# Decoder layer in split precision: the context is loaded transposed by element-wise DMAs instead of being transposed on TensorE

## The chip, the cores and the metric

The kernel runs on one core of a Trainium2 chip. The metric is the device time in microseconds (us), the median of several executions. The core has TensorE (PE, matrix products and transposes into the PSUM banks), VectorE (DVE), ScalarE (ACT), GpSimd (POOL) and SyncE (SP), each with its own instruction queue. Sixteen DMA engines move data between HBM and on-chip memory. DMAs are issued as instructions of SP's or ScalarE's queue.

## What is computed

x and ctx have 16 sequences of 128 tokens by 256 features. The layer adds three branches: attention with 16 heads of 128, a long convolution in which the context is key and value, and a linear layer with binarised weights.

```python
x = x + attn(layernorm(x), w_qkv, w_o)          # 16 heads of 128, softmax over keys, column sums weigh v
# convolution: head_dim 8, 16 channels; k_ = v_ = ctx, q_ = layernorm(x)
kv = jnp.einsum('bhil,bhjl->bijhl', k_, v_)
y = irfft(rfft(kv, n=2 * L) * rfft(ssm_kernel, n=2 * L))[..., :L]
out = jnp.einsum('bijhl,bhil->bjhl', y + kv * D, q_)
x = x + out
x = x + jnp.einsum('bsi,oi->bso', layernorm(x), bw) + bias
```

In the second branch the axis L of the convolution is the feature axis (256), and the 128 tokens are split into 16 channels of 8. The products of the context with itself therefore need features on partitions: that is why the context is needed transposed.

## The kernel before

The 16 sequences are worked through in GROUPS = 4 groups of NB = 4. Within a group a loop over 16 heads t = 0 to 15 carries the attention: projections of q and k (`project_qk`), the scores of the head before, the projection of v, the output product of head t-3 and the column sums of head t-2. Products are made in three passes of split values (hi and lo). One head takes some 7 us on TensorE. What belongs to the other two branches is put between these steps by tables that name (head, place): `OWN`, `SPILL`, `FORMER` and `OWN_LAST`. All of it goes through one PSUM bank, `bank_x`: TensorE writes it (`write_bank`, counted by `x_written`), ScalarE or VectorE reads it (`read_bank`, counted by `x_read`), and `bank_turn` tells the count that belongs to a use.

The context takes this way. SP loads `ctx_sb` as it lies in HBM, tokens on partitions, one DMA of 512 KB a group (lines 379 and 389). At heads 7 and 8, place 0 (after the q projection), TensorE turns one 128-feature chunk c for all four sequences by four transposes with the identity (`transpose_chunk`, L1094), and ScalarE copies the bank to `ctx_T`, which is laid out [chunk, channel, sequence, 8] (L607). GpSimd makes the 36 distinct pair products of every channel's 8 tokens in four quarters q (`products`, L461): eight instructions a quarter, one for each distance d, over both chunks. `products` 0 stands in GpSimd's queue at head 11, `products` 1 at 12, `products` 2 at 14, and `products` 3 at the start of the next group. `kv_ready` counts them. The convolutions (`convolve`, L1253 to L1255) wait for `kv_ready`; the first of a group stands at (12, 2).

Other work that is queued near by: in the first group GpSimd also splits the q and k weights of every head (`split_head`, L434 and L437), one head after another in the same queue, and SP loads and stores all weights; in later groups SP only brings the split weights of a head back (`load_split`, L317, two DMAs of 256 KB a head). ScalarE's queue has, for each head, the evictions of q and k (L543), the exponentials (L551), the evictions of v (`save_v`, L564) and the hi parts of probabilities and values (L559, L569).

Of the kernel before, what the change touches and what calls it, by code (L numbers as in the profile page):

```python
# [25 lines left out]
ALU = mybir.AluOpType  # L26
# [4 lines left out]
def decoder_layer(nc, x, ctx_in, w_qkv, w_o, ssm, skip, w_lin, bias, out):  # L31
# [20 lines left out]

    OWN = {(7, 0): ("ctx", 0), (8, 0): ("ctx", 1)}
    for h, at in enumerate([(12, 2), (12, 3), (13, 1), (14, 2), (14, 3), (15, 0), (15, 1), (15, 3)]):
        OWN[at] = ("conv", h)

# [1 line left out]
    FORMER = {**SPILL, (5, 0): ("ln2", 0), (5, 2): ("ln2", 1), (9, 3): ("back", 0), (11, 3): ("back", 1),  # L60
              (13, 0): ("ln3", 0), (13, 2): ("ln3", 1), (13, 3): ("lin", 0), (14, 1): ("lin", 1)}
    LATE = 10
    OWN_LAST = {(7, 0): ("ctx", 0), (8, 0): ("ctx", 1)}
    for h, at in enumerate([(12, 2), (12, 3), (13, 1), (14, 0), (14, 2), (14, 3), (15, 0), (15, 1), (15, 2), (15, 3)]):
        OWN_LAST[at] = ("conv", h)
    USES = {"first": {**OWN, (6, 2): ("lin_w", 0)}, "middle": {**OWN, **FORMER}, "last": {**OWN_LAST, **FORMER}}
# [22 lines left out]
    with ctx:  # L89
# [40 lines left out]
        vals_hi = sb("vals_hi", [TOK], FR)  # L130
        vals_lo = sb("vals_lo", [TOK], FR)

        ctx_T = sb("ctx_T", [KC, CH, NB, CI])
        KV, PRODUCTS = 2 * KC * QH * NB * TRI, CI * 2 * KC * CH * CI
        shared = sb("shared", [KV + 4 * KC * 2 * HD])
        kv_mem = shared[:, 0:KV]
# [162 lines left out]
        def _(sp):  # L299
# [67 lines left out]
            def group(kind, g, last):  # L367
                for h in range(2, HEADS):
                    if kind == "first":
                        load_raw(h)  # L370
                        keep_head(h - 2)
                    elif not (last and h in HALVES):
                        load_split(g, h)
                    if kind == "first" and h % 2 == 1 and h // 2 + 1 < PAIRS:
                        load_prep(h // 2 + 1)
                    if kind == "first" and h in (4, 6, 8):
                        toeplitz_part(h // 2 - 2)
                    if h == 5 and kind == "first":
                        sp.dma_start(ctx_sb[:, :, :], ctx_dram[0]).then_inc(ctx_loaded, 16)
                    if h == 12 and kind == "first":  # L380
                        sp.dma_start(bias_sb[:, :], bias.rearrange("(a n) -> a n", a=1).partition_broadcast(P)
                                     ).then_inc(y_free, 16)
                        sp.dma_start(x2[:, :, :], x_dram[0]).then_inc(x2_loaded, 16)
                    if h == (5 if kind == "first" else 2) and not last:
                        sp.wait_ge(xT_ready, 2 * g + 2)
                        load_x(g + 1)
                    if h == 10 and not last:
                        sp.wait_ge(x_written, bank_turn(kind, g, ("ctx", 1)))
                        sp.dma_start(ctx_sb[:, :, :], ctx_dram[g + 1]).then_inc(ctx_loaded, 16)
                if kind == "first":  # L390
                    keep_head(HEADS - 2)
                    keep_head(HEADS - 1)
                    for stored in w_stored:
                        sp.wait_ge(stored, 16 * HEADS)
                if last:
                    for h in (10, 11, 12, 14, 15):
                        load_pair(h)
                if not last:
                    load_split(g + 1, 0)
                    load_split(g + 1, 1)  # L400
                if kind != "first":
                    sp.wait_ge(y_biased, 2 * g)
                    sp.wait_ge(ln_ready[2], 2 * g)
                    sp.dma_start(x2[:, :, :], x_dram[g]).then_inc(x2_loaded, 16)
                    store_y(kind, g)
# [18 lines left out]
        def _(pool):  # L424
# [20 lines left out]
            def products(kind, g, q):  # L445

                if q < 2:
                    pool.wait_ge(x_read, bank_turn(kind, g, ("ctx", 1)))
                    if q == 0 and kind != "first":
                        pool.wait_ge(mix_ready, 2 * g)  # L450
                elif q == 2:
                    pool.wait_ge(x_written, bank_turn(kind, g, ("conv", QH - 1)))
                elif kind == "tail":
                    pool.wait_ge(x_written, bank_turn("last", LAST, ("conv", 2 * QH - 1)))
                else:
                    pool.wait_ge(x_written, bank_turn(kind, g, ("late", CH // 2)) - 1)
                for d in range(CI):
                    k_i = ctx_T[:, :, q * QH:(q + 1) * QH, :, 0:CI - d].rearrange("p c h b i -> p c (h b) i")
                    k_j = ctx_T[:, :, q * QH:(q + 1) * QH, :, d:CI].rearrange("p c h b i -> p c (h b) i")
                    o = kv[:, q % 2, :, :, :, DIAG[d]:DIAG[d] + CI - d].rearrange("p c h b t -> p c (h b) t")  # L460
                    last = nc.gpsimd.tensor_tensor(o, k_i, k_j, ALU.mult)  # L461
                last.then_inc(kv_ready, 1)

            def add_bias(kind, g, s):
# [65 lines left out]
        def _(act):  # L530
# [40 lines left out]
            def prep_high(p):  # L571
# [3 lines left out]
                                     ACT.Copy).then_inc(prep_hi_ready, 1)  # L575
                nc.scalar.activation(wo_hi[:, 2 * p:2 * p + 2], wo_sb[:, p % 2], ACT.Copy).then_inc(prep_hi_ready, 1)

            def read_bank(kind, g, at):

                what, n = USES[kind].get(at, ("", 0))  # L580
                b_h_i = bank_x[:, :].rearrange("p (b h i) -> p b h i", b=NB, h=CH)
                if what == "ctx":
                    after(act, kv_ready, 4 * g)
                    o, i = ctx_T[:, n].rearrange("p h b i -> p b h i"), b_h_i
                elif what in ("conv", "late"):
                    if n == 0 and kind != "first":
                        act.wait_ge(gated_ready, 2 * g)
                    o = conv[:, :, :, n].rearrange("p b c t -> p c b t")
                    i = bank_x[:, 0:KC * NB * TRI].rearrange("p (c b t) -> p c b t", c=KC, b=NB)
                elif what == "lin_w":  # L590
                    o, i = lin_hi[:, :, :].rearrange("p c n -> p (c n)"), bank_x[:, :]
                elif what == "ln2":
                    half = ln2_T[:, 2 * n:2 * n + 2].rearrange("p b c h i -> p (b c) h i")
                    half_bank = bank_x[:, :].rearrange("p (b c h i) -> p (b c) h i", b=2, c=KC, h=CH)
                    act.wait_ge(x_written, bank_turn(kind, g, (what, n)))
                    nc.scalar.activation(half[:, :, :, 0:CI], half_bank, ACT.Copy)
                    o, i = half[:, :, :, CI:WRAP], half_bank[:, :, :, 0:WRAP - CI]
                elif what == "ln3":
                    o, i = ln3_hi[:, :, 2 * n * P:(2 * n + 2) * P], bank_x[:, :].rearrange("p (c t) -> p c t", c=KC)
                else:  # L600
                    return
                if what != "ln2":
                    act.wait_ge(x_written, bank_turn(kind, g, (what, n)))
                if what in ("lin_w", "ln3"):
                    nc.scalar.activation(o, i, ACT.Copy).then_inc(x_hi_ready, 1)
                else:
                    nc.scalar.activation(o, i, ACT.Copy).then_inc(x_read, 1)  # L607

            def group(kind, g, last):
                for t in range(HEADS):  # L610
# [13 lines left out]
                    save_v(g, t)  # L624
                    if kind == "first" and t == 0:
                        prep_high(1)
                    if kind == "first" and t % 2 == 1 and t // 2 + 2 < PAIRS:
                        prep_high(t // 2 + 2)
                    if t == HEADS - 1 and last:
# [454 lines left out]
        def _(pe):  # L1084
# [3 lines left out]
                nc.tensor.matmul(out_, a_hi, b_lo, start=False, stop=False)  # L1088
                return nc.tensor.matmul(out_, a_lo, b_hi, start=False, stop=stop)  # L1089

            def transpose_chunk(o, src, c):

                for b in range(NB):
                    last = nc.tensor.transpose(o[:, b * P:(b + 1) * P], src[:, b, c * P:(c + 1) * P], ident[:, :])  # L1094
                return last

            def transpose_half(s, by_tile=False, o=bank_x):

                for c in range(KC):
# [173 lines left out]
            def write_bank(kind, g, at):  # L1273
# [6 lines left out]
                if what == "ln2":  # L1280
                    pe.wait_ge(ln_ready[1], 2 * (g - 1) + n + 1)
                    last = transpose_half(n, True)
                elif what == "ctx":
                    pe.wait_ge(ctx_loaded, 16 * g + 16)
                    last = transpose_chunk(bank_x, ctx_sb, n)
                elif what == "back":
                    pe.wait_ge(mix_ready, 2 * (g - 1) + n + 1)
                    last = back_to_tokens(range(2 * n, 2 * n + 2))
                elif what == "ln3":
                    pe.wait_ge(ln_ready[2], 2 * (g - 1) + n + 1)  # L1290
                    last = transpose_half(n)
                elif what == "lin":
                    last = linear(n)
                elif what in ("conv", "late"):
                    if kind == "first" and n == 0:
                        pe.wait_ge(toeplitz_loaded, 16)
                    last = convolve(g - 1 if what == "late" else g, n)
                else:
                    last = transpose_lin()
# [144 lines left out]
```

## Time and profile before

| | us |
|---|---|
| median of 3 runs | 550.8 (550.7 to 550.82) |
| the profiled execution, its own time | 550.96 |
| its span in the profile | 549.2 |
| PE busy | 542.5 (99%) |
| ScalarE busy | 331.6 (60%) |
| GpSimd busy | 133.3 (24%) |
| DMA queue q1, share of 16 engines' span | 32.0% |

The span is what the profile covers; 1.8 us of the execution lie outside it. Busy times are sums over an engine's instructions; matmuls are pipelined, so PE's busy time is not its minimum. Times in the timelines count from the start of the span. A DMA's data travels as packets, and the DMA view counts them, their bytes and the share of the time of the 16 engines that they took. Issue instructions of DMAs are shown as SPq.

### The profile page before, as it was taken

The page shows a single profiled execution, that of the slowest core. Times are in us where ns is not written, and L with a number is a line of the kernel's source. Part 1 is how long each engine was busy: PE and PEld are TensorE (multiplying, and loading weights), DVE is VectorE, ACT ScalarE, POOL GpSimd, SP SyncE. Part 2 cuts the span into 40 slices and gives each one's busy share as a digit, 9 for nine tenths or more (in the row PEclk, how much of TensorE's full clock was granted, in tenths as well). Part 3 has the DMA queues.
Part 4 walks back from the last instruction along what each step waited for, and adds up shares of the span by engine and source line. Part 5 has one row for each costly group of instructions (what it writes and reads, how often), then busy time and mean ns, then how long its engine had stood idle before and what let it go on. Part 6 is the DMA issues. An engine that isn't in the chain of part 4 may idle for free.

```text
span 549.2 us, 9828 instructions
## 1 busy us (share of the span) xinstructions
PE 542.5 (99%) x3457; PEld 487.3 (89%) x3457; DVE 386.6 (70%) x722; ACT 331.6 (60%) x972; POOL 133.3 (24%) x199
## 2 busy tenths in 40 slices
PE   8999999999999999999999999999999999999997
PEld 6888888898888888889888888899988889999996
DVE  5688666664767888654486899764457788863787
ACT  3777666666656665556566665655665666555623
POOL 4543385242110003523020002612201000352201
PEclk9999999999999999999999999999999999999999
DMA  7999473213122232116112232123212214225001
GB/s 244 287 341 353 140 217 137 78 38 116 40 78 77 99 95 77 40 39 192 64 53 78 77 116 78 38 78 115 78 40 78 76 39 145 89 78 154 0 2 39
DMA packets 46562, 57.70 MB, mean 105 GB/s; under 512 B 3473, under 2 KB 31537, under 8 KB 46385
## 3 DMA queue, kind: packets, MB, share of 16 engines
q1 hardware_dynamic: 46512, 57.07, 32.0%
q8 instruction: 28, 0.46, 0.4%
q14 instruction: 22, 0.17, 0.1%
HBM read 46.55 MB, written 12.61 MB: 108 GB/s over the span
## 4 chain that ended last, share of the span: by engine, by line
PE 92%; DVE 4%; ACT 2%; issue 1%; DMA 1%; POOL 0%; DVEq 0%; ACTq 0%
PE bank_s L1175 10%; PE bank_q L1089 5%; PE bank_v L1089 5%; PE bank_q L1087 5%; PE bank_o L1087 5%; PE bank_o L1089 5%; PE bank_v L1087 5%; PE bank_q L1088 5%; PE bank_o L1088 5%; PE bank_v L1088 5%; PE bank_k L1087 5%; PE bank_k L1089 5%; PE bank_k L1088 5%; PE bank_x L1253 3%; PE bank_c L1184 3%; PE bank_c L1186 3%
## 5 line engine op out<-in xcount | busy, mean ns | idle before, releaser
L461 POOL TENSOR_TENSOR shared<-ctx_T 128x256 f32<-128x256 f32 (+7 forms) x128 | 67.5, 562 | 230.4 <-DVE ln L813 161.6
L551 ACT ACTIVATE probs<-bank_s,neg_max 128x128 f32<-128x128 f32 x256 | 90.7, 369 | 53.7 <-DVE neg_max L758 53.6
L782 DVE TENSOR_TENSOR v_sb<-bank_c,v_sb 128x512 f32<-128x512 f32 x64 | 44.2, 691 | 61.3 <-PE bank_c L1186 60.1
L774 DVE TENSOR_TENSOR probs_lo<-probs,probs_hi 128x512 fp32r<-128x512 f32 x64 | 50.6, 790 | 35.3 <-ACT probs_hi L559 35.1
L1087 PE MATMUL bank_o<-wo_hi,vals_hi 128*128 128x256 f32 x252 | 71.1, 282 | 0.0
L1089 PE MATMUL bank_o<-wo_hi,vals_lo 128*128 128x256 f32 x252 | 70.6, 280 | 0.0
L1088 PE MATMUL bank_o<-wo_lo,vals_hi 128*128 128x256 f32 x252 | 70.6, 280 | 0.0
L569 ACT ACTIVATE vals_hi<-v_sb 128x512 fp32r<-128x512 f32 x63 | 39.7, 630 | 48.4 <-DVE v_sb L782 48.4
L1175 PEld LDWEIGHTS bank_s<-arena 128*128 128x128 f32 x512 | 65.3, 191 | 3.0
L1175 PE MATMUL bank_s<-arena 128*128 128x128 f32 x512 | 67.4, 274 | 0.0
L758 DVE TENSOR_REDUCE neg_max<-bank_s 128x4 f32<-128x512 f32 x64 | 44.1, 689 | 30.6 <-PE bank_s L1175 29.7
L1087 PE MATMUL bank_v<-xT_hi,wv_hi 128*128 128x512 f32 (+1 forms) x140 | 57.7, 412 | 0.0
L1087 PE MATMUL bank_q<-xT_hi,w_hi 128*128 128x512 f32 (+1 forms) x142 | 55.3, 390 | 0.1
L607 ACT ACTIVATE conv<-bank_x 128x288 f32<-128x288 f32 x58 | 23.9, 412 | 51.5 <-PE bank_x L1255 48.4
L1087 PE MATMUL bank_k<-xT_hi,w_hi 128*128 128x512 f32 (+1 forms) x142 | 54.2, 382 | 0.0
L1089 PE MATMUL bank_q<-xT_hi,w_lo 128*128 128x512 f32 (+1 forms) x142 | 52.9, 372 | 0.0
L551 ACT ACTIVATION_READ_ACCUMULATOR probs<-bank_s,neg_max 128x1 f32 x256 | 52.7, 206 | 0.0
L1088 PE MATMUL bank_q<-xT_lo,w_hi 128*128 128x512 f32 (+1 forms) x142 | 52.7, 371 | 0.0
L1089 PE MATMUL bank_k<-xT_hi,w_lo 128*128 128x512 f32 (+1 forms) x142 | 52.5, 370 | 0.0
L1089 PE MATMUL bank_v<-xT_hi,wv_lo 128*128 128x512 f32 (+1 forms) x140 | 52.5, 375 | 0.0
L1088 PE MATMUL bank_k<-xT_lo,w_hi 128*128 128x512 f32 (+1 forms) x142 | 52.4, 369 | 0.0
L1088 PE MATMUL bank_v<-xT_lo,wv_hi 128*128 128x512 f32 (+1 forms) x140 | 52.1, 372 | 0.0
(214 smaller groups left out, 1271.6 us busy)
## 6 DMA issues: line engine op xcount, KB each, us to landing
w_hi<-split_weights SPq DMA_DIRECT2D x52, 256.0 KB, 2.6
w_lo<-split_weights SPq DMA_DIRECT2D x52, 256.0 KB, 2.9
w_raw<-in_L_attn_w_qkv SPq DMA_DIRECT2D x32, 128.0 KB, 3.5
split_weights<-w_hi SPq DMA_DIRECT2D x16, 256.0 KB, 2.9
split_weights<-w_lo SPq DMA_DIRECT2D x16, 256.0 KB, 4.1
arena<-in_x SPq DMA_DIRECT2D x8, 256.0 KB, 4.2
shared<-in_L_attn_w_qkv SPq DMA_DIRECT2D x8, 256.0 KB, 4.1
shared<-in_L_attn_w_o SPq DMA_DIRECT2D x8, 256.0 KB, 4.8
```

The source lines that it names most:

```text
L461: last = nc.gpsimd.tensor_tensor(o, k_i, k_j, ALU.mult)
L551: last = nc.scalar.activation(probs[:, b], bank_s[:, b * SEQ:(b + 1) * SEQ], ACT.Exp, bias=neg_max[:, h % 2, b:b + 1], accum_out=row_sum[: ...
L569: nc.scalar.activation(vals_hi[:, :], v_sb[:, h % VBUF], ACT.Copy).then_inc(vals_hi_ready, 1)
L607: nc.scalar.activation(o, i, ACT.Copy).then_inc(x_read, 1)
L758: nc.vector.tensor_reduce(out=neg_max[:, h % 2], in_=bank_s[:, :].rearrange("p (b k) -> p b k", b=NB), op=ALU.max, axis=AX.X, negate=True) ...
L774: nc.vector.tensor_tensor(probs_lo[:, h % 2], probs[:, :, :], probs_hi[:, h % 2].bitcast(F32), ALU.subtract).then_inc(probs_lo_ready, 1)
L782: nc.vector.tensor_tensor(v, bank_c[:, :], v, ALU.mult).then_inc(vals_ready, 1)
L1087: nc.tensor.matmul(out_, a_hi, b_hi, start=start, stop=False)
L1088: nc.tensor.matmul(out_, a_hi, b_lo, start=False, stop=False)
L1089: return nc.tensor.matmul(out_, a_lo, b_hi, start=False, stop=stop)
L1175: last = nc.tensor.matmul(bank_s[:, s], qk[:, 0, r, s], qk[:, 1, r, s], start=True, stop=True)
L1184: nc.tensor.matmul(bank_c[:, :], ones, probs_hi[:, h % 2].rearrange("p b k -> p (b k)"), start=True, stop=False)
```

## The change

`ctx_T` gets the layout [chunk, sequence, 128 tokens]. It is filled by 8 DMAs a group, one for each pair of chunk and sequence, whose source in HBM is read transposed: the innermost step of the source is one row (256 elements), so every element of 4 bytes is a piece of its own. They are issued from ScalarE's queue after `save_v` of heads 1 to 8. The loads of `ctx_sb`, the two entries of `bank_x` a group, the transposes and their evictions are gone. GpSimd waits for all 8 loads, and makes its products chunk by chunk, 16 instructions a quarter.

```diff
-    OWN = {(7, 0): ("ctx", 0), (8, 0): ("ctx", 1)}
+    OWN = {}
...
-    OWN_LAST = {(7, 0): ("ctx", 0), (8, 0): ("ctx", 1)}
+    OWN_LAST = {}
...
-        ctx_T = sb("ctx_T", [KC, CH, NB, CI])
+        ctx_T = sb("ctx_T", [KC, NB, CH * CI])
...
-                    if h == 5 and kind == "first":
-                        sp.dma_start(ctx_sb[:, :, :], ctx_dram[0]).then_inc(ctx_loaded, 16)
...
-                    if h == 10 and not last:
-                        sp.wait_ge(x_written, bank_turn(kind, g, ("ctx", 1)))
-                        sp.dma_start(ctx_sb[:, :, :], ctx_dram[g + 1]).then_inc(ctx_loaded, 16)
...
-                    pool.wait_ge(x_read, bank_turn(kind, g, ("ctx", 1)))
+                    pool.wait_ge(ctx_loaded, 16 * KC * NB * (g + 1))
...
                 for d in range(CI):
-                    k_i = ctx_T[:, :, q * QH:(q + 1) * QH, :, 0:CI - d].rearrange("p c h b i -> p c (h b) i")
-                    k_j = ctx_T[:, :, q * QH:(q + 1) * QH, :, d:CI].rearrange("p c h b i -> p c (h b) i")
-                    o = kv[:, q % 2, :, :, :, DIAG[d]:DIAG[d] + CI - d].rearrange("p c h b t -> p c (h b) t")
-                    last = nc.gpsimd.tensor_tensor(o, k_i, k_j, ALU.mult)
+                    for c in range(KC):
+                        keys = ctx_T[:, c, :, q * QH * CI:(q + 1) * QH * CI].rearrange("p b (h i) -> p h b i", i=CI)
+                        last = nc.gpsimd.tensor_tensor(kv[:, q % 2, c, :, :, DIAG[d]:DIAG[d] + CI - d],
+                                                       keys[:, :, :, 0:CI - d], keys[:, :, :, d:CI], ALU.mult)
...
+            def load_ctx(g, piece):
+
+                c, b = piece // NB, piece % NB
+                if piece == 0:
+                    after(act, kv_ready, 4 * g)
+                nc.scalar.dma_start(ctx_T[:, c, b], ctx_in[g * NB + b, :, c * P:(c + 1) * P].rearrange("s d -> d s"),
+                                    allow_slow_non_contiguous=True).then_inc(ctx_loaded, 16)
+
...
-                if what == "ctx":
-                    after(act, kv_ready, 4 * g)
-                    o, i = ctx_T[:, n].rearrange("p h b i -> p b h i"), b_h_i
-                elif what in ("conv", "late"):
+                if what in ("conv", "late"):
...
                     save_v(g, t)
...
+                    if 1 <= t < 1 + KC * NB:
+                        load_ctx(g, t - 1)
...
-                elif what == "ctx":
-                    pe.wait_ge(ctx_loaded, 16 * g + 16)
-                    last = transpose_chunk(bank_x, ctx_sb, n)
```

On ScalarE, in the second group (group 1), this is head 7 and the start of head 8 before: the row that fills `ctx_T` reads the bank between q's eviction and the hi part of the probabilities.

```order
L551 ACTIVATE probs,row_sum<-bank_s,neg_max 128x128 x4
L564 ACTIVATE v_sb<-bank_v 128x512
L569 ACTIVATE vals_hi<-v_sb 128x512
L543 ACTIVATE arena<-bank_q 128x512
L607 ACTIVATE ctx_T<-bank_x 128x4x16x8
L559 ACTIVATE probs_hi<-probs 128x512
L543 ACTIVATE arena<-bank_k 128x512
L551 ACTIVATE probs,row_sum<-bank_s,neg_max 128x128 x4
```

The same place of the queue in the changed kernel:

```order
L546 ACTIVATE probs,row_sum<-bank_s,neg_max 128x128 x4
L559 ACTIVATE v_sb<-bank_v 128x512
L578 DMA ctx_T<-in_ctx 128x128x1
L564 ACTIVATE vals_hi<-v_sb 128x512
L538 ACTIVATE arena<-bank_q 128x512
L554 ACTIVATE probs_hi<-probs 128x512
L538 ACTIVATE arena<-bank_k 128x512
L546 ACTIVATE probs,row_sum<-bank_s,neg_max 128x128 x4
```

The eviction is gone, and after every v eviction of heads 1 to 8 stands a DMA of 128 by 128 pieces of 1 element, ahead of all of ScalarE's work for the next head.

On GpSimd, in the first group, `products` 0 stands between the split of the weights of head 11 and that of head 12. Before:

```order
L437 TENSOR_TENSOR w_lo<-w_raw,w_hi 128x512
L461 TENSOR_TENSOR shared<-ctx_T 128x32x8
L461 TENSOR_TENSOR shared<-ctx_T 128x32x7
L461 TENSOR_TENSOR shared<-ctx_T 128x32x6
L461 TENSOR_TENSOR shared<-ctx_T 128x32x5
L461 TENSOR_TENSOR shared<-ctx_T 128x32x4
L461 TENSOR_TENSOR shared<-ctx_T 128x32x3
L461 TENSOR_TENSOR shared<-ctx_T 128x32x2
L461 TENSOR_TENSOR shared<-ctx_T 128x32
L434 TENSOR_TENSOR w_hi<-w_raw,zero 128x512
L437 TENSOR_TENSOR w_lo<-w_raw,w_hi 128x512
```

And now:

```order
L432 TENSOR_TENSOR w_lo<-w_raw,w_hi 128x512
L455 TENSOR_TENSOR shared<-ctx_T 128x16x8 x2
L455 TENSOR_TENSOR shared<-ctx_T 128x16x7 x2
L455 TENSOR_TENSOR shared<-ctx_T 128x16x6 x2
L455 TENSOR_TENSOR shared<-ctx_T 128x16x5 x2
L455 TENSOR_TENSOR shared<-ctx_T 128x16x4 x2
L455 TENSOR_TENSOR shared<-ctx_T 128x16x3 x2
L455 TENSOR_TENSOR shared<-ctx_T 128x16x2 x2
L455 TENSOR_TENSOR shared<-ctx_T 128x16 x2
L429 TENSOR_TENSOR w_hi<-w_raw,zero 128x512
L432 TENSOR_TENSOR w_lo<-w_raw,w_hi 128x512
```

The place is the same, with twice as many instructions of half the size; the split of head 12 still stands behind them.

## Rows read from the trace of the kernel before

**Rows 1.** The page: busy times and the chain that ended last.

```profile
PE 542.5 (99%) x3457; PEld 487.3 (89%) x3457; DVE 386.6 (70%) x722; ACT 331.6 (60%) x972; POOL 133.3 (24%) x199
...
PE 92%; DVE 4%; ACT 2%; issue 1%; DMA 1%; POOL 0%; DVEq 0%; ACTq 0%
```

**Rows 2.** TensorE's timeline in group 1, head 7: start, us, engine, line, operation.

```profile
178.59 0.39 PE L1089 MATMUL bank_q<-xT_hi,w_lo 128*128 128x512 f32 x1
178.82 0.60 PE L1094 MATMUL bank_x<-ident,arena 128*128 128x128 f32 x4
179.17 0.48 PE L1087 MATMUL bank_k<-xT_hi,w_hi 128*128 128x512 f32 x1
179.49 0.40 PE L1088 MATMUL bank_k<-xT_lo,w_hi 128*128 128x512 f32 x1
```

**Rows 3.** Groups by line and form: us busy, mean ns; then idle before.

```profile
L461 POOL TENSOR_TENSOR shared<-ctx_T 128x256 f32<-128x256 f32 x16 | 11.6, 724 | 230.4 <-DVE ln L813 161.6 <-PE bank_x L1255 68.7
...
L461 POOL TENSOR_TENSOR shared<-ctx_T 128x32 f32<-128x32 f32 x16 | 5.5, 346 | 0.0
...
L607 ACT ACTIVATE ctx_T<-bank_x 128x512 f32<-128x512 f32 x8 | 4.7, 593 | 0.0
```

**Rows 4.** DMA view, 197.985 to 198.045 us: queue, packets, MB, share of 16 engines.

```profile
q1 hardware_dynamic: 8, 0.00, 7.5%
```

**Rows 5.** DMA view, 64.9 to 65.1 us: nearly all packets have 512 bytes.

```profile
q1 hardware_dynamic: 140, 0.07, 112.3%
```

**Rows 6.** ScalarE's timeline: v of head 1 leaves, first group, then group 1.

```profile
19.97 0.61 ACT L564 ACTIVATE v_sb<-bank_v 128x512 f32<-128x512 f32 x1
...
137.35 0.60 ACT L564 ACTIVATE v_sb<-bank_v 128x512 f32<-128x512 f32 x1
```

**Rows 7.** Busy time by stretch: PE, PEld, DVE, ACT, POOL, clock, DMA share, GB/s.

```profile
20.60:27.00 6.40, 6.30 (x32) 5.04 (x31) 4.74 (x8) 4.91 (x15) 2.65 (x2) 1.00 0.95 295
27.00:40.00 13.00, 13.00 (x78) 11.45 (x78) 11.04 (x19) 9.69 (x30) 5.88 (x4) 1.00 1.04 336
40.00:53.00 13.00, 13.00 (x80) 11.57 (x79) 11.20 (x17) 9.15 (x28) 5.00 (x4) 1.00 0.99 367
53.00:66.00 13.00, 13.00 (x79) 11.34 (x78) 7.79 (x13) 9.86 (x28) 5.30 (x4) 1.00 0.36 124
66.00:78.60 12.60, 12.60 (x74) 11.00 (x74) 8.25 (x15) 8.42 (x23) 8.40 (x11) 1.00 0.89 274
138.00:211.00 73.00, 73.00 (x437) 64.38 (x436) 59.13 (x112) 45.06 (x132) 4.05 (x6) 1.00 0.23 74
```

**Rows 8.** The page's DMA issues: KB each, us from issue to landing.

```profile
w_hi<-split_weights SPq DMA_DIRECT2D x52, 256.0 KB, 2.6
```

**Rows 9.** GpSimd's timeline in the first group, from head 10 to 12.

```profile
72.77 4.84 POOL L461 TENSOR_TENSOR shared<-ctx_T 128x256 f32<-128x256 f32 x8
77.57 1.03 POOL L434 TENSOR_TENSOR w_hi<-w_raw,zero 128x512 fp32r<-128x512 f32 x1
78.68 1.63 POOL L437 TENSOR_TENSOR w_lo<-w_raw,w_hi 128x512 fp32r<-128x512 f32 x1
```

**Rows 10.** TensorE's timeline, first group: head 12 begins.

```profile
87.81 0.39 PE L1087 MATMUL bank_q<-xT_hi,w_hi 128*128 128x512 f32 x1
```

**Rows 11.** GpSimd and TensorE around the first convolution of group 1.

```profile
209.72 4.17 POOL L461 TENSOR_TENSOR shared<-ctx_T 128x256 f32<-128x256 f32 x8 [53.84 <-DVE ln L813]
...
217.46 0.41 PE L1253 MATMUL bank_x<-shared,toeplitz 128*128 128x144 f32 x2
```

**Rows 12.** SP's timeline behind a DMA of 2048 packets of 1 KB (26.79).

```profile
26.79 0.65 SPq L361 DMA_DIRECT2D toeplitz_rows<-padded_kernel  x1
30.61 3.64 SPq L304 DMA_DIRECT2D w_raw<-in_L_attn_w_qkv  x2
34.30 1.65 SPq L310 DMA_DIRECT2D split_weights<-w_hi  x1
35.99 0.43 SPq L310 DMA_DIRECT2D split_weights<-w_lo  x1
```

More of the change, by code:

```diff
@@ L576, in prep_high @@
                 nc.scalar.activation(wo_hi[:, 2 * p:2 * p + 2], wo_sb[:, p % 2], ACT.Copy).then_inc(prep_hi_ready, 1)
+            def load_ctx(g, piece):
[4 more added lines that the diff above has]
+                                    allow_slow_non_contiguous=True).then_inc(ctx_loaded, 16)
             def read_bank(kind, g, at):
                 what, n = USES[kind].get(at, ("", 0))
-                b_h_i = bank_x[:, :].rearrange("p (b h i) -> p b h i", b=NB, h=CH)
-                if what == "ctx":
-                    after(act, kv_ready, 4 * g)
-                    o, i = ctx_T[:, n].rearrange("p h b i -> p b h i"), b_h_i
-                elif what in ("conv", "late"):
+                if what in ("conv", "late"):
                     if n == 0 and kind != "first":
@@ L1089, in three @@
                 return nc.tensor.matmul(out_, a_lo, b_hi, start=False, stop=stop)
[L1091 to L1095, printed above, removed]
             def transpose_half(s, by_tile=False, o=bank_x):
```

## The prediction, made before the changed kernel was run

> **What bounds the kernel now.** I read the page first, and in it the busy times and the chain that ended last [rows 1]. TensorE is busy for 542.5 of 549.2 us and carries 92% of the chain: what lengthens or shortens its stream of work shows in the end time almost one to one, and nothing else does as long as TensorE never waits. ScalarE (60%) and GpSimd (24%) have room. So three questions remain: what TensorE loses as work, what new waits reach it, and at which place. For the first I read its timeline around the transposes, for the second the DMA view, since the change moves the whole context through packets of one element, and for the places the timelines of GpSimd and TensorE where the products are made and first used. The profiled execution took 550.96 us, 0.16 over the median of the runs; the sum is made against it and needs no correction that matters.
>
> **What is taken away.** At head 7 the four transposes start at 178.82 and the next projection at 179.17; its second matmul follows after 0.32 us more, where two matmuls otherwise start 0.23 apart [rows 2]. Without the transposes the step from 178.82 to 179.49 would take 0.23: they cost 0.44 us. Two a group, four groups: 8 x 0.44 = 3.5 us off TensorE, all of it on the path. The 8 evictions of 0.59 us [rows 3] were under ScalarE's idle share and give nothing. SP loses four loads and a wait at head 10; nothing waits behind them.
>
> **The products.** An instruction of 256 elements takes 724 ns and one of 32 takes 346 [rows 3]: some 292 ns fixed and 1.69 ns an element. Half the size and twice the number keeps the 1152 elements of a quarter and makes 16 x 292 + 1152 x 1.69 = 6.6 us of it; before it was 4.84 and 4.17 [rows 9, 11] (twice the 4.84, which is 9.7, is the bound from above). In group 1 `products` 0 ran from 209.72 to 213.89 and the first convolution starts at 217.46 [rows 11]: 3.6 us cover hides the added 2.4. The last quarter, in the tail, has some slack of the same kind. I take 0, up to 4 x 2 = 8 us if the upper bound holds.
>
> **The issue of the loads.** 32 DMA instructions go to ScalarE. SP's take 0.43 to 0.65 us where nothing holds them [rows 12]; ScalarE is busy for 45.06 of 73 us [rows 7], so 0.5 us a head is under its idle time: 0. The wait of piece 0 for the products of the group before is met long before head 1 ends.
>
> **The price of a packet.** This decides. Each load reads 128 x 128 pieces of one element, as the order shows: 16384 packets of 4 bytes, 1024 for each of 16 engines. The trace has no such load. From below: in a stretch with only 4-byte packets, the completion writes behind a load, 8 packets took 7.5% of 16 engines for 0.06 us [rows 4], 9.0 ns each. From above: 140 packets, nearly all of 512 bytes, took 112.3% of 16 engines for 0.2 us [rows 5], 25.7 ns each; a packet of 4 bytes that is read in HBM and written on chip as those are should not take more. By size it is like the first, by what it does like the second, and I take the middle in ratio, 15 ns. With D for the engine time of a group's 8 loads, D = 8 x 1024 x 15 ns = 122.9 us; at 9.0 it is 73.7, at 25.7 it is 210.5. Four groups share 549 us, some 137 us each, so even before any detail it is plain that little of D at 15 ns finds cover.
>
> The Trainium skill (DMA: Bandwidth & Descriptors, Rules for kernel authors) says that a strided last dimension becomes one descriptor per element and should be rearranged, and (Specifications) that below 512 bytes the engine does read-modify-write. No row here shows the second; it would speak for the upper bound.
>
> **First group.** Piece 0 is issued when v of head 1 has left, at some 20.5 us [rows 6]. The engines are not free: the shares of the stretches up to 78.6 us come to 0.95 x 6.4 + 1.04 x 13 + 0.99 x 13 + 0.36 x 13 + 0.89 x 12.6 = 48.4 us of work [rows 7]; two context loads of 512 KB, 1.4 us each at 371 GB/s (367 at a share of 0.99), are gone from it, which leaves 45.6. Landing adds 1.9 us (a load of 256 KB lands after 2.6 and has 0.7 of transfer) [rows 8]. The context is there at 20.5 + 45.6 + D + 1.9 = 68.0 + D. When is it needed? GpSimd waits for it in `products` 0, and behind that wait, in the same queue, stands the split of head 12's weights, 2.7 us (77.57 to 80.31) [rows 9]. TensorE begins head 12 at 87.81 [rows 10]. So the context must be there at 87.81 - 2.7 - 6.6 = 78.5, and TensorE stalls for 68.0 + D - 78.5 = D - 10.5 = 112.4 us. This stall falls at head 12's q projection, not at a convolution.
>
> **The other groups.** Piece 0 is issued at 137.95 [rows 6]. Other traffic is 0.23 x 73 = 16.8 us [rows 7], 15.4 without the context. The context is there at 137.95 + 15.4 + D + 1.9 = 155.3 + D. It must be there 6.6 us ahead of the first convolution at 217.46 [rows 11], at 210.9. The stall is D - 55.6 = 67.3 us, three times.
>
> **The sum.** 550.96 - 3.5 + (D - 10.5) + 3 (D - 55.6) = 4 D + 370.2, as long as D is over 55.6. With D = 122.9 it is 861.7, forecast as 862 us. At the ends of the packet's price it is 665 and 1212.
>
> **Rivals.**
> 1. ScalarE is held at the issue. A DMA of 2048 packets was issued at 26.79 in 0.65 us; the next ones of the same queue took 3.64 for two and 1.65 for one, and are at their usual 0.43 only at 35.99 [rows 12]. So a queue takes in some hundred packets for each engine and then makes the issuer wait; a piece here has 1024. If the issue itself holds ScalarE until its piece is nearly through, a head takes the piece (15.4 us), 1.7 of other traffic and ScalarE's own 4.5 (45.06 us in 73, a head of some 7.3) one after another: 21.6 in place of 7.3. That is 8 x 14.3 = 114 us a group, 457 in all, and some 32 more in the first group for its denser traffic: 547.5 + 489 = 1036 us; 838 and 1384 at the two ends. Against it: the DMA of 2048 was itself issued in 0.65 us, so only the following one may be held, and then the total stays that of the sum, with the stall at heads 2 to 8 instead of 12.
> 2. The packets go faster than their recorded time. In rows 5 the recorded times overlap: 16 x 200 / 140 = 22.9 ns from start to start against 25.7, 2.9 less. Taken off 9.0 it leaves 6.1 ns, D = 50 us. Then groups 1 to 3 hide their loads, and the first stalls for 39.5: 550.96 - 3.5 + 39.5 = 587 us. Between this and 9.0 ns lies 587 to 665. The Trainium skill (DMA: Bandwidth & Descriptors, Why small descriptors are slow) has an overhead of about 3 cycles a packet beside the 32-byte beats; one beat at its 850 MHz would be an estimate of 4.7 ns, which makes 575 us in the same way.
> 3. Packets slower than those of 512 bytes, because each is a read of its own in HBM, whose delay isn't covered. The 128 packets an engine of the DMA above kept the queue held until 35.99, which is 9.2 us or 72 ns a packet, other traffic included. By it D = 590 and the time 2730 us; at 50 ns it is 2009.
> 4. Faster than before. It needs the loads to stay under the other work in the first group too, whose window has room for 10.5 us: a D of at most 10.5 leaves the whole 3.5 us, 547.5 us, and the loads would have to cost 1.3 ns a packet, as when an engine moved a partition's 128 elements as one packet instead of one by one. The point from which it decides is D = 14.0, 1.7 ns a packet: above it the kernel is slower. Nothing in the rows is near this.
>
> **Chances.** The forecast's mechanism, 665 to 1212: 0.50. ScalarE held, 838 to 1384: 0.20. Quick packets, 555 to 665: 0.12. Packets over 26 ns: 0.10. Hidden, 547.5: 0.05. Within 0.2% (1.1 us, about what a measurement of this kernel can tell from no change): 0.03. The range of 8 in 10 leaves out the two last cases, the quickest quarter of the third and most of the slow packets: 580 to 1600 us. Faster 0.05, same 0.03, slower 0.92.
>
> **What would show it.** The count of packets under 512 bytes should rise from 3473 to some 528,000, and the DMA row of the page should stand near 9 tenths for most of the span; the ratio of q1's share and its packets gives the price of one. On GpSimd the wait ahead of the first products should be for a DMA of `ctx_T`, near 112 us in the first group, and in the others a DMA should take the place of DVE as what the products waited for last; TensorE's idle time should fall at head 12's q projection in the first group (released by the split weights) and at the first convolution in the rest. If ScalarE is held instead, TensorE waits in heads 1 to 8 for evictions, and ScalarE's DMA instructions last many us. The transposes' 3.5 us show as a step from one q matmul to the next of 0.23 at heads 7 and 8. A quarter of the products should take 6.6 us. The prediction is wrong if a packet costs under 9 or over 26 ns, and its account of the place if the stalls stand elsewhere.

## The result, and the profile after

The changed kernel takes 674.9 us in the median (674.5 to 678.6), the kernel before 550.8: a ratio of 1.226, 95% interval 1.223 to 1.229. It is slower by 124 us, where 311 were forecast. The profiled execution took 678.55 us, the longest of the five; its span is 676.7 us, 127.5 more than before, so its parts add up to some 3.5 us more than the medians do.

The page of the changed kernel: busy times, the slices of PE, clock and DMA, the DMA queues, and the chain that ended last.

```profile
PE 571.8 (85%) x3425; PEld 507.0 (75%) x3425; DVE 379.2 (56%) x722; ACT 324.3 (48%) x964; POOL 150.4 (22%) x327
...
PE   8727477789999588699999688699999597989998
...
PEclk9959688889999798799999898799999897999999
DMA  8999999913259999811359999822349899943300
...
q10 hardware_dynamic: 524800, 2.10, 45.9%
q1 hardware_dynamic: 44400, 54.97, 25.7%
...
PE 50%; issue 23%; ACT 10%; DVE 7%; DMA 5%; ACTq 2%; POOL 1%; SPq 0%; DVEq 0%
```

Against [rows 1] TensorE has fallen from 99% to 85% of a longer span. The new queue q10 is ScalarE's: 524,288 packets of one element and 16 completion writes for each of 32 loads, 2.10 MB, and they take 45.9% of the engines' span. The slices of DMA show four blocks of 8s and 9s, one a group, and PE's dips lie in them. In the chain 23% are "issue", time in which an engine waited for nothing that the profile shows.

The DMA view from 196 to 200 us, where a load runs and nothing else moves:

```profile
DMA packets 6772, 0.03 MB, mean 7 GB/s; under 512 B 6772, under 2 KB 6772, under 8 KB 6772
...
q10 hardware_dynamic: 6772, 0.03, 90.6%
```

6772 packets in 4 us on 16 engines are 9.45 ns from one to the next on an engine (90.6% of it recorded, 8.6 ns a packet, beside the 9.0 of [rows 4]). A load of 16384 takes 9.68 us, and D, the 8 loads of a group, is 77.4 us where I had taken 122.9.

Where it is paid, the view of waits shows (us in total, times, longest), with the loads' own row (ns, shortest, median, longest) and their time to landing:

```profile
DVE vals_lo L787 <- ACT vals_hi L564: 139.8, 25, 18.5
ACT vals_hi L564 <- issue: 135.5, 18, 18.9
...
PE bank_o L1088 <- DVE vals_lo L787: 72.3, 16, 17.3
...
PE bank_x L1097 <- ACT ln_T L606: 20.4, 3, 7.8
...
PE bank_q L1088 <- POOL w_lo L432: 2.9, 1, 2.9
```

```profile
L578 ACTq DMA_DIRECT2D ctx_T<-in_ctx x32: 374/6667/20838, 18.5 to 573.5; - x32
...
DMA to landing us min/median/max: 13.2/20.7/31.8
```

A free issue takes 0.374 us, the median one 6.67, the longest 20.8. ScalarE can't go on to the hi part of the values (`vals_high`, the instruction behind the load), VectorE waits for that, and TensorE's output product waits for VectorE. These waits and those for ScalarE's `ln_T` make 92.7 of TensorE's 104.9 idle us. The split weights of the first group, for which I had forecast a wait of 112.4 us, cost it 2.9, and loads of weights 2.8. ScalarE's timeline in group 1, heads 2 and 3, gives one such hold whole (the exponentials left out):

```profile
211.51 5.25 ACTq L578 DMA_DIRECT2D ctx_T<-in_ctx  x1
...
212.23 0.60 ACT L559 ACTIVATE v_sb<-bank_v 128x512 f32<-128x512 f32 x1
216.81 0.41 ACT L606 ACTIVATE conv<-bank_x 128x288 f32<-128x288 f32 x1 [3.98 <-issue]
```

The DMA instruction is taken up at 211.51, while the work ahead of it still runs (v is evicted at 212.23), and is done at 216.76; the eviction of the convolution runs only then. The load before was issued at 203.13 and held in the same way, until 205.96: from the end of one issue to the end of the next lie 10.8 us, about the time of one load (9.6 to 14.2 us over the group). What ends a hold can be read from the packets. The DMA view from 194 to 216.76 us, the end of the third issue of the group, has for ScalarE's queue:

```profile
q10 hardware_dynamic: 31465, 0.13, 75.7%
```

A load makes 16400 packets with its completion writes, so the first load is through and 92% of the second have started when the third is taken. Counted in this way, it is 90 to 100% of the load before at the end of each of the 28 held issues. GpSimd's timeline gives the start of the products (the first quarter of the first two groups):

```profile
136.32 5.19 POOL L455 TENSOR_TENSOR shared<-ctx_T 128x128 f32<-128x128 f32 x16 [16.93 <-DMA ctx_T<-in_ctx]
...
291.30 5.74 POOL L455 TENSOR_TENSOR shared<-ctx_T 128x128 f32<-128x128 f32 x16 [77.31 <-DVE ln L814]
```

Before, these starts were 72.77 and 209.72 [rows 9, 11]. The first comes 63.5 us later, and the second 18.0 more (the third and fourth, read in the same way, 23.3 and 22.3). As an account of the loss by groups this is a little off, as the products can start late without TensorE being as late. The eviction of v of head 1, which stands at one place of the attention's stream, is at 195.46, 349.17 and 502.82 in groups 1 to 3, where it was at 137.35, 267.64 and 397.88: the groups lose 58.1, 23.4, 23.4 and 22.6 us.

### The profile page after: what moved, and what is told of

It is laid out like the page before. It is cut to its first block, busy times and chain, and to the rows that moved or that the text cites. A ratio compares the mean times of both kernels' runs of the same rounds, so it can differ in the third digit from the quotient of the medians.

```text
span 676.7 us, 9898 instructions
## 1 busy us (share of the span) xinstructions
PE 571.8 (85%) x3425; PEld 507.0 (75%) x3425; DVE 379.2 (56%) x722; ACT 324.3 (48%) x964; POOL 150.4 (22%) x327
## 3 DMA queue, kind: packets, MB, share of 16 engines
q10 hardware_dynamic: 524800, 2.10, 45.9%
## 4 chain that ended last, share of the span: by engine, by line
PE 50%; issue 23%; ACT 10%; DVE 7%; DMA 5%; ACTq 2%; POOL 1%; SPq 0%; DVEq 0%
PE bank_s L1170 5%; DMA ctx_T<-in_ctx 4%; ACT probs L546 3%; PE bank_o L1088 3%; PE bank_v L1090 3%; PE bank_v L1088 3%; PE bank_v L1089 3%; PE bank_o L1090 3%; PE bank_o L1089 3%; PE bank_q L1088 3%; PE bank_q L1090 3%; PE bank_q L1089 3%; PE bank_k L1088 2%; PE bank_k L1090 2%; PE bank_k L1089 2%
## 5 line engine op out<-in xcount | busy, mean ns | idle before, releaser
L455 POOL TENSOR_TENSOR shared<-ctx_T 128x128 f32<-128x128 f32 (+7 forms) x256 | 86.8, 376 | 305.9 <-DVE ln L814 154.5
L1088 PE MATMUL bank_o<-wo_hi,vals_hi 128*128 128x256 f32 x252 | 79.2, 314 | 72.3 <-DVE vals_lo L787 72.3
L787 DVE TENSOR_TENSOR vals_lo<-v_sb,vals_hi 128x512 fp32r<-128x512 f32 x63 | 47.9, 761 | 140.7 <-ACT vals_hi L564 139.8
L1088 PEld LDWEIGHTS bank_o<-wo_hi,vals_hi 128*128 128x128 f32 x252 | 53.5, 212 | 80.7 <-issue 47.3
L1090 PE MATMUL bank_o<-wo_hi,vals_lo 128*128 128x256 f32 x252 | 77.0, 305 | 0.0
L1089 PE MATMUL bank_o<-wo_lo,vals_hi 128*128 128x256 f32 x252 | 76.9, 305 | 0.0
L775 DVE TENSOR_TENSOR probs_lo<-probs,probs_hi 128x512 fp32r<-128x512 f32 x64 | 48.9, 763 | 35.5 <-ACT probs_hi L554 35.5
L1088 PE MATMUL bank_q<-xT_hi,w_hi 128*128 128x512 f32 (+1 forms) x142 | 57.4, 404 | 3.8 <-POOL w_lo L432 2.9
L1089 PEld LDWEIGHTS bank_o<-wo_lo,vals_hi 128*128 128x128 f32 x252 | 54.0, 214 | 1.7
L1090 PEld LDWEIGHTS bank_o<-wo_hi,vals_lo 128*128 128x128 f32 x252 | 54.1, 215 | 0.0
```

The lines of the kernel that those rows point to most:

```text
L455: last = nc.gpsimd.tensor_tensor(kv[:, q % 2, c, :, :, DIAG[d]:DIAG[d] + CI - d], keys[:, :, :, 0:CI - d], keys[:, :, :, d:CI], ALU.mult)
L775: nc.vector.tensor_tensor(probs_lo[:, h % 2], probs[:, :, :], probs_hi[:, h % 2].bitcast(F32), ALU.subtract).then_inc(probs_lo_ready, 1)
L787: nc.vector.tensor_tensor(vals_lo[:, :], v_sb[:, h % VBUF], vals_hi[:, :].bitcast(F32), ALU.subtract).then_inc(vals_lo_ready, 1)
L1088: nc.tensor.matmul(out_, a_hi, b_hi, start=start, stop=False)
```

## The experiments

Each diff is against the changed kernel unless it says otherwise. A time stands with its ratio to the kernel before in the same job and the 95% interval.

**Loads of rows instead of elements.** Only the access pattern of the source changes; the values in `ctx_T` are not the transposed ones. In the next four runs the values are wrong too.

```diff
-nc.scalar.dma_start(ctx_T[:, c, b], ctx_in[g * NB + b, :, c * P:(c + 1) * P].rearrange("s d -> d s"), ...)
+nc.scalar.dma_start(ctx_T[:, c, b], ctx_in[g * NB + b, :, c * P:(c + 1) * P])
```

> The changed kernel with each of its 32 loads reading its 64 KB as rows of 512 bytes (not turned, so the context's values stand in the wrong places; the number, size, queue and place of the loads stay). Theory A (the price of the packets of one element makes the whole loss): 128 packets a load in place of 16384, nothing late, and what is left is the 3.5 us of the transposes: 547.3 us, 546.5 to 548.5. Theory B (32 DMA instructions in ScalarE's queue or the 16 small products a quarter cost something of their own): 551 us or more.

546.5 us, 0.9925 (0.9912 to 0.9937). The whole loss comes from the element-wise pattern; 32 DMA instructions in ScalarE's queue and the small products cost nothing. Without transposes the kernel gains 4.3 us, 0.8 more than their 3.5.

**Pieces of two elements.** The same bytes in half the packets, from every second row.

```diff
+src = ctx_in[g * NB + b, :, c * P:(c + 1) * P]
+pairs = bass.AP(src.tensor, src.offset, [[1, P], [2 * DM, P // 2], [1, 2]])
```

> The changed kernel with the loads made of pieces of two elements (8 bytes) of each second row: the same bytes and places of issue, half the packets, wrong values. Theory A1 (a packet costs 9.5 ns whatever it carries): 38.9 us of engine time a group; the first group is late by 38.9 - 10.5 = 28.4 us, the others not at all: 550.8 - 3.5 + 28.4 = 576 us, 565 to 590. Theory A2 (the price goes by bytes or elements): the engine time stays and so do the 675 us. With a load of 4.9 us and a head of 7.3 ScalarE's DMA instructions should last under 1 us in groups 1 to 3.

633.5 us, 1.150 (1.148 to 1.152). Neither: the load still took its time, though the packets were half. The DMA view of this run from 178 to 182 us:

```profile
q10 hardware_dynamic: 3397, 0.03, 43.5%
```

3397 packets in 4 us, 9.65 us for the 8192 of a load, with the engines recorded as busy for 43.5%. Something else than the recorded time of the packets sets the pace here; what it is stays open. The edit had changed two things at once, size and distance of the rows, and the next two runs take them apart.

**Half a load: one element of each second row.** GpSimd clears `ctx_T` once ahead of the loads, and half of it stays zero.

```diff
+part = bass.AP(src.tensor, src.offset, [[1, P], [2 * DM, P // 2], [1, 1]])
```

> The changed kernel with each load cut to half: one element of each second row, so 8192 packets of 4 bytes whose addresses are 2 KB apart, the rows that the run with pairs read. Half of ctx_T keeps zeros, so the values are wrong. Theory P (the price goes by elements, 0.59 ns each over all engines, whether two travel in a packet or one): a load takes 4.8 us where nothing disturbs it, and the time is near 576 us, 560 to 600. Theory S (rows 2 KB apart are served at half the rate): a load takes 9.7 us as the run with pairs had it, and the time is near 633 us.

629.1 us, 1.142 (1.139 to 1.145). The view from 178 to 182 us:

```profile
q10 hardware_dynamic: 3401, 0.01, 42.9%
```

The same pace with 4 bytes a packet as with 8. Theory S holds: size is not what counts, and with rows 2 KB apart packets come at half the rate.

**Pieces of four elements, rows 1 KB apart.**

```diff
+part = bass.AP(src.tensor, src.offset, [[1, P], [DM, P // 4], [1, 4]])
```

> The changed kernel with each load made of pieces of four elements (16 bytes) of 32 rows 1 KB apart, 4096 packets, wrong values. Theory P (price by elements): 16384 elements take 9.7 us again, 620 to 680 us. Theory S (price by packets, and doubled where rows lie 2 KB apart): 2.4 us a load, 546.5 to 555 us.

556.2 us, 1.010 (1.008 to 1.011). The view from 146 to 148 us:

```profile
q10 hardware_dynamic: 3290, 0.05, 82.0%
```

3290 in 2 us is 9.7 ns from one to the next on an engine, for 16 bytes as for 4. So with rows 1 KB apart the price goes by packets. The time is 1 us over the expected span; the longest issue still took 8.3 us, in the dense start of the first group, the median 0.37.

**Elements along a row.**

```diff
+part = bass.AP(src.tensor, src.offset - c * P, [[DM, P], [2, P], [1, 1]])
```

> The changed kernel with the same 16384 packets of 4 bytes a load, but read along rows (every second element of a row for each partition), wrong values. If the engines' time for a packet of one element is the floor, nothing changes: 9.5 ns a packet, 675 us, 665 to 690. If the reading down a column of HBM rows costs something, it is faster by more than 20 us.

705.7 us, 1.281 (1.276 to 1.285), slower than down the column and outside both expectations. q10 shows 58.6% of 706.3 us for its 524,800 packets, 12.6 ns of recorded time each, where the changed kernel has 9.5 by the same reckoning. The pace of the packets is another matter: the view from 220 to 224 us has

```profile
q10 hardware_dynamic: 7834, 0.03, 170.7%
```

or 8.2 ns from one to the next on an engine, closer than down the column, with recorded times that overlap. Why the kernel loses all the same is open; this way of reading along rows, at any rate, spares the kernel no time.

**The loads from SyncE's queue.** `load_ctx` stands in SyncE's loop, behind the weight loads of the head.

```diff
-                    if 1 <= t < 1 + KC * NB:
-                        load_ctx(g, t - 1)
+                    if h < 2 + KC * NB:
+                        load_ctx(g, h - 2)
```

> The changed kernel with the 8 loads of a group issued from SyncE's queue (one behind the weight loads of heads 2 to 9 each) and none from ScalarE's. Theory A (what costs is the engine time of the packets in a window that is too short, ScalarE is only where it is paid): still 650 to 720 us; TensorE now waits for weights that stand behind a load in SyncE's queue, or for the products. Theory C (what costs is that ScalarE itself is held for up to 20 us while its evictions wait): SyncE has idle time, and the time falls under 600 us.

699.3 us, 1.268 (1.265 to 1.272). Not ScalarE's fault alone: now the weights stand behind the packets, and GpSimd, ScalarE and TensorE wait for them. GpSimd's wait for the stores was 4.6 us in the changed kernel. The view of waits of this run:

```profile
POOL w_hi L439 <- DMA split_weights<-w_lo: 99.2, 9, 17.0
...
PEld bank_q L1096 <- DMA w_lo<-split_weights: 62.2, 18, 5.2
```

**The kernel before, with the same loads into an unused tile.** No engine computes with their data; ScalarE only makes sure, before it issues a load, that the one four before it has landed. The diff is against the kernel before.

```diff
+                    if 1 <= t < 1 + KC * NB:
+                        load_unused(g, t - 1)
```

> The kernel before, whole, with 8 added element-wise loads a group of the same form at the same places of ScalarE's queue, into a tile that nobody reads; GpSimd doesn't wait for them. Theory C (ScalarE held at the issue is the loss): as the changed kernel plus the 3.5 us of the transposes, 675 to 690 us. Theory D (the loss is the late context at the products): ScalarE's holds are covered, 551 to 565 us.

680.5 us, 1.235 (1.234 to 1.237), some 2 us over the changed kernel plus what the transposes cost. Its view of waits repeats the changed kernel's:

```profile
DVE vals_lo L799 <- ACT vals_hi L573: 141.9, 23, 19.4
ACT vals_hi L573 <- issue: 133.9, 16, 19.8
```

A late context is not needed for the loss: loads in ScalarE's queue that nothing waits for are enough.

**The loads spread, first group by transposes.** A version meant to win: group 0 keeps the transposes, groups 1 to 3 get element-wise loads into two buffers in turn (`ctx_T` and the region of `ctx_sb`), one every second head.

```diff
+    FAR, NEAR = (9, 11, 13, 15), (1, 3, 5, 7)
...
+                    if t in FAR and not last:
+                        load_ctx(g + 1, FAR.index(t))
+                    if t in NEAR and kind != "first":
+                        load_ctx(g, len(FAR) + NEAR.index(t))
```

> A version meant to beat both: the first group takes its context by TensorE's transposes as before; the contexts of groups 1 to 3 come by the element-wise loads, into two buffers in turn, one load every second head from ScalarE (heads 9, 11, 13, 15 of the group before and 1, 3, 5, 7). A load of some 10 us has 14.6 us until the next. Theory A (the loss is that the loads' time doesn't fit the window): ScalarE's DMA instructions last under 1 us, and 6 of 8 transposes' sets are saved: 550.8 - 6 x 0.44 = 548.2 us, 546.8 to 549. Rival (the packets delay the weight loads beside them even when they fit): over 551 us.

548.1 us, 0.9949 (0.9935 to 0.9962), as expected to 0.1 us: 0.5% faster than the kernel before, little but clear of the interval. 24 loads, the same 16384 packets each, issued 13.8 us apart or more, and the instruction is never held:

```profile
L588 ACTq DMA_DIRECT2D arena<-in_ctx x16: 374/374/425, 72.0 to 440.8; - x16
L588 ACTq DMA_DIRECT2D ctx_T<-in_ctx x8: 374/374/375, 196.0 to 311.5; - x8
...
DMA to landing us min/median/max: 12.2/13.3/15.6
```

**The same at eight heads in a row.** The diff is against the spread version.

```diff
-    FAR, NEAR = (9, 11, 13, 15), (1, 3, 5, 7)
+    FAR, NEAR = (9, 10, 11, 12, 13, 14, 15), (1,)
```

> The mixed version with its loads at eight heads in a row (9 to 15 of the group before and head 1) instead of every second head. The context still has until head 11, so a window is never too short. Theory W (the loss comes when the context is late at the products, the sum's form): no change, 548 us. Theory H (ScalarE is held when it issues a load while the one before still runs, 11 us a load with the weights' share against a head of 7.3): 7 x (11 - 7.3) = 26 us a group, less what ScalarE has in hand, three groups: 595 to 630 us.

593.7 us, 1.078 (1.075 to 1.080), 45.6 us over the spread loads, 15 a group; 1.3 us under the expected span. The context has as much time as in the run before, no wait of GpSimd's for it is left in the view of waits, and theory W falls. The distance of two loads decides, not the window.

```profile
L588 ACTq DMA_DIRECT2D arena<-in_ctx x16: 374/4840/9173, 71.8 to 440.4; - x16
L588 ACTq DMA_DIRECT2D ctx_T<-in_ctx x8: 374/3637/7547, 215.8 to 298.8; - x8
```

**The spread loads from SyncE.** `load_ctx` stands in SyncE's loop; the diff is against the spread version.

```diff
-    FAR, NEAR = (9, 11, 13, 15), (1, 3, 5, 7)
+    FAR, NEAR = (9, 11, 13, 15), (2, 4, 6, 8)
```

> The mixed version, with its spaced loads issued from SyncE's queue in place of ScalarE's (groups 1 to 3; heads 9, 11, 13, 15 of the group before and 2, 4, 6, 8). If only the spacing matters and no engine is held: 548 us as the mixed version. If a queue takes its DMAs in order, the weights of a head stand behind some 10 us of packets, with about 9 us of time in hand: a stall of 1 to 4 us at some of the 24 loads, 555 to 620 us.

573.1 us, 1.040 (1.038 to 1.041). The issues of the loads themselves are short (median 0.43 us), but what stands behind them in the same queue waits: a load of x was held for 10.7 us, GpSimd's split waited 35.2 us in all for stores of weights (6.8 in the spread version), and ScalarE 26.1 for `w_o`. So the spread loads are free only in a queue that nothing else is hurried in; crowded, the kernel takes 699 us with them in SyncE's queue and 675 in ScalarE's.

**The first group alone.** Against the spread version: the same, with group 0's context by element-wise loads at heads 1 to 8.

```diff
+                    if kind == "first" and 1 <= t < 1 + KC * NB:
+                        load_ctx(0, t - 1)
```

> The mixed version with the first group's context by element-wise loads at heads 1 to 8 of the first group, as in the changed kernel; groups 1 to 3 stay spaced. The loss of the first group alone: its products began 63.5 us later in the changed kernel, so 548.1 - 0.9 + 63.5 = 611 us, 600 to 620. The spaced groups should add nothing.

607.1 us, 1.102 (1.099 to 1.104): 59.0 us over the spread version, near the 58.1 that the changed kernel loses in its first group (both without that group's transposes). The 63.5 of the expectation was the delay of the products, not of TensorE. The ninth load, the first of group 1, was still held for 8.6 us here, as it came one head behind the eighth; the others took 0.37 to 0.39.

**The products chunk by chunk alone**, in the kernel before (diff as the change's, products and layout only).

> The kernel before with the new layout of ctx_T and GpSimd's products chunk by chunk alone; transposes, bank uses and evictions stay. If the longer quarters are under other work: 550.7 us, within 1 us. If they reach TensorE (first convolution of a group, or the tail): up to 4 x 2.4 = 10 us more.

550.7 us, 1.000 (0.999 to 1.001): covered.

## Why the prediction came out as it did

- **The price of a packet: the step that failed first, a term of the sum that was taken too large.** "By size it is like the first, by what it does like the second, and I take the middle in ratio, 15 ns." It is 9.45 ns, at the lower end. The rows had it: the completion writes' 9.0 ns was near the price, what a packet does raised it by little, and the run with 16-byte packets gives 9.7. With D = 77.4 in place of 122.9 the sum 4 D + 370.2 gives 680 us for 675 measured. The range of 580 to 1600 held the time; the forecast of 862 overstated the loss 2.5 times.
- **The wait: the second step that failed.** I let TensorE stall because the context comes late to the products. The run with an unused tile loses as much without any such wait, and the run at eight heads in a row loses 46 us with a window that is long enough. What stands in its place: a second load is held at ScalarE's issue until the first is nearly through, 9.7 us and the weights' share against a head of 7.3. Rival 1 named this row [rows 12], and its last sentence, that only the following load may be held and the total then stays that of the sum with the stall at heads 2 to 8, is what happened as to the place, and near enough as to the total. Its own price (1036, a load holding its own issue) did not: the first load of groups 1 to 3 is issued in 0.375 us.
- **That the sum with the measured D comes within 5 us is in part luck.** D - 10.5 gives 67 us with the measured D for the first group, which lost 58.1; D - 55.6 gives 21.8 for each other group, and they lost 22.6 to 23.4, but 15 in the run with eight loads in a row, where the context was never waited for. The sum's 132 us are idle time of TensorE; in the profiled execution its idle time grew by 98.2, and the other 29.3 are busy time, at a lower clock (last section), which has no term in the sum.
- **The transposes.** 3.5 us expected; 4.3 in the run of rows over all four groups, and 2.6 in the spread version for three, where 6 x 0.44 is 2.6. The rest, 0.8 over the expected 3.5, would by this fall to the first group, where two context loads of 512 KB went too; it is no more than the runs of one kernel differ by, and it was not taken apart.
- **The products**: 6.6 us a quarter expected, 5.19 and 5.74 in the rows above, and covered, as the run of them alone shows.
- **SyncE's loads** were taken as unhurt; landing of `w_lo` went from 2.9 to 4.5 us, and TensorE waited for weights 2.8 us in all.
- **Rivals 2 and 3** fall by 9.45 ns: packets follow each other at 9.45 ns, not quicker than the 8.6 that are recorded, and no longer delay shows at this distance of rows. Rival 4, faster, came true only in the spread version, and by another way than the price of a packet: there each load has two heads of other work to itself.

The Trainium skill (DMA: Bandwidth & Descriptors, Rules for kernel authors) advises against a strided last dimension; the trace agrees for the change, 124 us slower with 16384 packets a load, and not for the spread version, 2.6 us faster with the same packets. From the Trainium skill (DMA: Bandwidth & Descriptors, Why small descriptors are slow) I had worked out an estimate of 4.7 ns a packet; the trace has 9.45, and the measurement decides.

## What to carry to other kernels

Price a DMA by its packets first: 16384 packets of one element cost 9.7 us of all engines here, and a packet of 16 bytes cost what one of 4 did, with rows 1 KB apart. Such a load that is issued while the one before still runs in the same queue holds the issuing engine, with everything behind it, until the one before is nearly through. So give such loads a distance over their own time, and not only a window that is long enough. In the queue of the engine with slack, with two buffers, they were free in groups 1 to 3, and the transposes' time there was a net gain of 2.6 us.

## What the runs showed that I had not expected

- Rows of the source 2 KB apart instead of 1 KB halve the pace: 850 packets a us in place of 1693, for packets of 4 as of 8 bytes, while the engines are recorded as 43% busy. Reading along the rows in steps of 8 bytes made the kernel slower too (705.7 us), though its packets started 8.2 ns apart in the stretch above.
- The stalls went with a lower clock of TensorE. In the changed kernel's windows (PE, PEld, DVE, ACT, POOL, then clock and DMA share) the two stretches in which TensorE idled have a granted clock under 1, and the one between, in which it didn't, has the full clock:

```profile
40.00:60.00 20.00, 12.45 (x58) 10.70 (x59) 7.85 (x15) 8.50 (x26) 2.33 (x2) 0.69 0.86 45
...
180.00:200.00 20.00, 20.00 (x122) 17.82 (x121) 9.54 (x17) 12.14 (x34) 5.90 (x16) 1.00 0.43 81
...
220.00:240.00 20.00, 12.18 (x62) 10.38 (x61) 8.20 (x15) 7.74 (x26) 0.00 (x0) 0.83 0.92 45
```

A clock of 0.69 is a mean over its two levels, 2.4 and 1.2 GHz. TensorE's busy time rose from 542.5 to 571.8 us with 32 instructions fewer: of the 127.5 us, 98 are idle time (104.9 in place of 6.7) and 29 are busy time. The run with loads of rows has the same 3425 matmuls, hardly a stall (5.6 us idle) and a granted clock of 1.00, and is busy for 539.5 us.
